# GpSimd writes the normalised rows of groups 1 to 8, list 2's pads are cleared earlier, and the kernel's top is reordered

**Trace summary.** One profiled execution on the slowest core, in us unless ns is written; L12 is line 12 of the kernel. 1 busy time (PEld: TensorE's weight loads), 2 busy tenths in 40 slices (PEclk: granted clock), 3 DMA queues, 4 the chain that ended last, 5 costly groups with the idle time before them and its releaser, 6 DMA issues.

```text
span 449.2 us, 11441 instructions
## 1 busy us (share of the span) xinstructions
PE 371.2 (83%) x2972; PEld 346.4 (77%) x2982; DVE 250.2 (56%) x981; ACT 232.7 (52%) x580; POOL 257.6 (57%) x284
## 2 busy tenths in 40 slices
PE   2779968878877768925999999993499999999991
PEld 1568857766765657925999999992499999999991
DVE  2589898998868757611544444442044444444441
ACT  1479957686754654412555555551155555555540
POOL 5113124757881067777777666665046665776663
PEclk9999999999966978976999999997599999999996
DMA  3254325545756325828988778836567776676610
GB/s 101 82 166 139 114 77 154 179 141 159 234 169 208 96 72 211 282 102 273 312 299 271 263 253 268 268 139 214 166 199 225 228 227 219 207 238 215 215 34 0
DMA packets 75547, 83.35 MB, mean 186 GB/s; under 512 B 10564, under 2 KB 60111, under 8 KB 75504
## 3 DMA queue, kind: packets, MB, share of 16 engines
q1 hardware_dynamic: 66032, 61.58, 44.5%
q0 software_dynamic: 9472, 21.26, 13.4%
HBM read 36.06 MB, written 28.94 MB: 145 GB/s over the span
## 4 chain that ended last, share of the span: by engine, by line
PE 47%; DVE 17%; issue 14%; POOL 9%; DMA 6%; SPq 4%; ACT 3%; POOLq 0%; DVEq 0%; ACTq 0%
PE bank L490 24%; PE bank L500 11%; POOL out_dram L1028 6%; PE bank L366 5%; DMA shared<-in_adj_dram 3%; DVE stats L675 2%; DVE h L685 2%; DVE R L731 2%; PE bank L412 2%; ACT R L549 2%; POOL sorted_rows L1006 2%; PE bank L414 2%; SPq L298 1%; PE bank L421 1%; DVE shared L708 1%
## 5 line engine op out<-in xcount | busy, mean ns | idle before, releaser
L490 PE MATMUL bank<-xT,w_t 128*128 128x128 f32 x1280 | 173.7, 280 | 2.8 <-issue 1.1
L490 PEld LDWEIGHTS bank<-xT,w_t 128*128 128x128 f32 x1280 | 159.8, 196 | 4.1 <-issue 4.0
L927 DVE TENSOR_TENSOR prob<-em,bank 128x256 f32<-128x256 f32 x160 | 67.4, 421 | 134.4 <-ACT em L619 99.2
L619 ACT ACTIVATE em<-bank 128x256 f32<-128x256 f32 x160 | 61.4, 385 | 110.9 <-PE bank L490 108.2
L1028 POOL DMA_INDIRECT out_dram<-R x80 | 78.6, 982 | 54.4 <-issue 31.1
L500 PE MATMUL bank<-W,prob 128*128 x640 | 98.1, 277 | 2.4 <-DVE prob L927 1.3
L1028 POOL DMA_INDIRECT sorted_rows<-R x80 | 78.7, 984 | 31.6 <-issue 29.6
L500 PEld LDWEIGHTS bank<-W,prob 128*128 128x128 f32 x640 | 84.5, 193 | 3.0 <-issue 3.0
L997 POOL TENSOR_TENSOR rstd<-var_eps,half_neg 128x4 f32<-128x4 f32 x32 | 32.4, 1022 | 80.4 <-DVE var_eps L691 80.2
L1006 POOL DMA_INDIRECT sorted_rows<-R,ROW x64 | 62.5, 977 | 18.6 <-issue 18.0
L366 PE MATMUL bank<-ident,R 128*128 128x128 f32 x224 | 37.7, 295 | 40.5 <-DMA R<-sorted_rows 25.3
(11 more groups left out here) (127 smaller groups left out, 375.9 us busy)
## 6 DMA issues: line engine op xcount, KB each, us to landing
R<-sorted_rows SPq DMA_DIRECT2D x160, 130.0 KB
w_t<-W SPq DMA_DIRECT2D x80, 256.0 KB, 2.4
W<-in_L_ffn_w_dram SPq DMA_DIRECT2D x48, 128.0 KB
sorted_rows<-pad SPq DMA_DIRECT2D x34, 130.0 KB, 3.6
R<-in_x_dram SPq DMA_DIRECT2D x16, 256.0 KB, 2.9
shared<-in_adj_dram SPq DMA_DIRECT2D x16, 256.0 KB, 3.6
sorted_rows<-R POOLq DMA_INDIRECT x80
out_dram<-R POOLq DMA_INDIRECT x80
```

The source lines that it names most:

```text
L490: ins = nc.tensor.matmul(H[k][:, m * P:(m + 1) * P], w_t[:, par, k, m * P:(m + 1) * P], xT[:, par, k * P:(k + 1) * P], start=True, stop=True)
L619: nc.scalar.activation(sil[:, k % 2, :], H[k][:, 0:HC * P], ACT.Silu).then_inc(silu_ready, 1)
L927: V.tensor_tensor(hidT[:, k, :], sil[:, k % 2, :], H[k][:, HC * P:2 * HC * P], ALU.mult).then_inc(hid_ready, 1)
```

**Timings so far.**

- median of 3 runs: 453.23 us (450.87 to 454.62)
- the profiled execution, its span: 450.98 us, 449.2 us
- busy: PE, DVE, ACT, POOL: 371.2, 250.2, 232.7, 257.6 us
- 14 to 60 us: busy PE, DVE, ACT: 41.21, 36.17, 35.22 of 46 us
- 60 to 125 us: busy PE, DVE, ACT: 51.32, 58.89, 44.25 of 65 us
- 190 to 207 us (into list 1's fifth quad): busy PE: 3.95 of 17 us
- 303 to 320 us (list 1 to list 2): busy PE: 4.29 of 17 us

**Computes.**

```python
def reference(x, adj, W, a, gate_w, gate_b, w1, w2, w3):
    h = layernorm(x)                                  # x: (64, 128, 128), f32
    Wh = einsum('bnd,fd->bnf', h, W)
    src, dst = Wh @ a[:128, 0], Wh @ a[128:, 0]
    e = src[:, :, None] + dst[:, None, :]
    e = where(e > 0, e, 0.2 * e)
    e = where(adj > 0, e, -9e15)
    x = x + einsum('bij,bjf->bif', softmax(e), Wh)
    y = layernorm(x)
    p, idx = top_k(softmax(y @ gate_w + gate_b), 2)   # 16 experts
    p = p / sum(p)
    for each row and each of its two experts:         # hidden size 256
        x += p * (silu(y @ w1[idx]) * (y @ w2[idx])) @ w3[idx]
    return x
```

**Modification.** GpSimd writes `h` of groups 1 to 8, between its first and its second root of an iteration; VectorE writes it for groups 0 and 9 to 15. Four dispatches move ahead of the last root (`16: 4`). List 2's pads are issued before list 1's fifth quad, no longer after list 1's last loads. At the top TensorE makes 12 products whose result nobody reads, ScalarE copies the three setup products, and the product that seeds the routing bank `RT` moves to the end of iteration 0.

```diff
+    MADE = range(1, 9)
+    WARM = 12
...
             load_up(3, 1)
-            for q in range(4, NQA):
-                load_up(q, q % 2)
+            for b in range(NE // QT):
+                clear_pads(1, b * QT, pad_in[1])
             sp.wait_ge(table_ready, 2)
...
             for q in (NQ, NQ + 1):
                 load_up(q, q % 2)
-            for b in range(NE // QT):
-                clear_pads(1, b * QT, pad_in[1])
             sp.wait_ge(pad_in[1], 16 * NE)
...
         def _(pe):
             TH, TP, TH2, E, WH, HP, LO, RT = bank
+            pe.wait_ge(const_steps, 7)
+            for _ in range(WARM):
+                nc.tensor.matmul(RT[:], ones_bf[:], ones_bf[:, 0:1].broadcast_to([P, GG * N]), start=True, stop=True)
...
-            nc.tensor.transpose(TH[:, 0:P], Wg[:], ident[:])
+            nc.tensor.transpose(TH2[:, 0:P], Wg[:], ident[:])
...
-            nc.tensor.matmul(RT[:], ident[:], h2T[:], start=True, stop=True).then_inc(r_seeded, 1)
-            pe.wait_ge(setup_v, 4)
...
                 if has(0):
-                    pe.wait_ge(h_ready, i + 1)
+                    if i in MADE:
+                        pe.wait_ge(h_made, i - MADE.start + 1)
+                    else:
+                        pe.wait_ge(h_ready, i + 1 - (len(MADE) if i >= MADE.stop else 0))
...
                 if has(0):
                     pe.wait_ge(hT_ready, i + 1)
+                    if i == 0:
+                        pe.wait_ge(setup_v, 4)
...
                     ins.then_inc(wh_done, 1)
+                if i == 0:
+                    nc.tensor.matmul(RT[:], ident[:], h2T[:], start=True, stop=True)
...
+            act.wait_ge(setup_p, 1)
+            for n, (dst, src) in enumerate(((dst_w, 2), (src_w, 1), (WgT, 0))):
+                nc.scalar.activation(dst[:], TH2[:, src * P:(src + 1) * P], ACT.Copy).then_inc(setup_v, 1)
             phases(iteration, choose, place, settle, lambda i: None)
...
             def iteration(i, par, has=lambda k: True, chosen=None):
-                if has(0):
+                if has(0) and i not in MADE:
                     dve.wait_ge(rstd1_ready, i + 1)
...
-            dve.wait_ge(setup_p, 1)
-            V.tensor_copy(WgT[:], TH[:, 0:P]).then_inc(setup_v, 1)
-            V.tensor_copy(src_w[:], TH[:, P:2 * P]).then_inc(setup_v, 1)
-            V.tensor_copy(dst_w[:], TH[:, 2 * P:3 * P]).then_inc(setup_v, 1)
             dve.wait_ge(const_steps, 18)
-            dve.wait_ge(r_seeded, 1)
...
+            def make_h(i):
+
+                par = i % 2
+                pool.wait_ge(rstd1_ready, i + 1)
+                if i >= 2:
+                    pool.wait_ge(h_turned, i - 1)
+                for t in range(GG):
+                    ins = g.tensor_scalar(h[:, par, t * D:(t + 1) * D], R[:, i * GG + t, D:2 * D], mv[:, 1 - par, t, 0:1],
+                                          rstd[:, 1 - par, t:t + 1], ALU.subtract, ALU.mult)
+                ins.then_inc(h_made, 1)
+
+            DISPATCHED = {8: 4, 9: 4, 10: 4, 11: 6, 12: 6, 13: 5, 14: 3, 16: 4}
             t = 0
             for i in range(-1, NI + 2):
                 if i + 1 < NI:
-                    root(var1_ready, rstd1_ready, i + 1, i % 2, 0, h_ready)
+                    root(var1_ready, rstd1_ready, i + 1, i % 2, 0, None)
+                    if i + 1 in MADE:
+                        make_h(i + 1)
                 if i >= 2:
                     root(var2_ready, rstd2_ready, i - 2, i % 2, GG, h2_ready)
```

More of the change, by code:

```diff
@@ L164, in gat_moe_kernel @@
         var2_ready, rstd2_ready = sem("var2_ready"), sem("rstd2_ready")
+        h_made = sem("h_made")
         h_ready, h_turned, hT_ready = sem("h_ready"), sem("h_turned"), sem("hT_ready")
@@ L173, in gat_moe_kernel @@
         a_steps, b_steps, t_steps = sem("a_steps"), sem("b_steps"), sem("t_steps")
-        r_seeded = sem("r_seeded")
         r_diff, r_exp = sem("r_diff"), sem("r_exp")
@@ L355, in _ @@
             pe.wait_ge(setup_v, 1)
-            nc.tensor.transpose(TH[:, 0:P], Wg[:], ident[:])
-            nc.tensor.matmul(TH[:, P:2 * P], Wg[:], a12b[:, 0, :], start=True, stop=True)
-            nc.tensor.matmul(TH[:, 2 * P:3 * P], Wg[:], a12b[:, 1, :], start=True, stop=True).then_inc(setup_p, 1)
+            nc.tensor.transpose(TH2[:, 0:P], Wg[:], ident[:])
+            nc.tensor.matmul(TH2[:, P:2 * P], Wg[:], a12b[:, 0, :], start=True, stop=True)
+            nc.tensor.matmul(TH2[:, 2 * P:3 * P], Wg[:], a12b[:, 1, :], start=True, stop=True).then_inc(setup_p, 1)
             Z = RT[:, 0:BT * NL * NE].rearrange("p (t c e) -> p t c e", c=NL, e=NE)
-            nc.tensor.matmul(RT[:], ident[:], h2T[:], start=True, stop=True).then_inc(r_seeded, 1)
-            pe.wait_ge(setup_v, 4)
             def turn(dst, src, last):
@@ L994, in root @@
                 pool.wait_ge(var, i + 1)
-                if i >= 2:
+                if i >= 2 and read is not None:
                     pool.wait_ge(read, i - 1)
+                if read is None and i >= 2 and i - 2 not in MADE:
+                    pool.wait_ge(h_ready, i - 1 - (len(MADE) if i - 2 >= MADE.stop else 0))
+                if read is None and i - 2 in MADE:
+                    pool.wait_ge(h_made, i - 2 - MADE.start + 1)
                 g.tensor_tensor(rstd[:, par, col:col + GG], var_eps[:, par, col:col + GG], half_neg[:], ALU.pow).then_inc(rstd_done, 1)
@@ L1007, in dispatch @@
                                         R[:, t, :], None).then_inc(dispatched_a if t < FIRST[EARLY] * GG else dispatched_b, 16)
-            DISPATCHED = {8: 4, 9: 4, 10: 4, 11: 6, 12: 6, 13: 5, 14: 3}
+            def make_h(i):
[8 more added lines that the diff above has]
+            DISPATCHED = {8: 4, 9: 4, 10: 4, 11: 6, 12: 6, 13: 5, 14: 3, 16: 4}
             t = 0
```

**Effect.** The edit cost 0.67% of the run time.

The kernel after took 454.54 us (median of 24 runs, 452.61 to 456.16) against 451.68 us before (24 runs, 449.42 to 454.62): ratio 1.0067, 95% interval 1.005 to 1.0085. It is slower by 0.7%. The profiled executions span 452.7 and 449.2 us.

A forecast was written before the change was run, and what follows sets the result against it. It saw four places with separate limits: TensorE waiting for VectorE at the top, VectorE and GpSimd's second root in groups 1 to 8, GpSimd's dispatches before list 1, the queue at list 2. 3 + 2 + 3 + 2 = 10, so 443 us, range 436 to 451.

The forecast's parts named there:

- the one on groups 1 to 8: Groups 1 to 8: VectorE sheds 1.12 us a group, 9 us in all; the later second root leaves 2 us gained.
- The price: GpSimd's `h`, groups 1 to 8: 0.3 to 0.56 us an operation, so the second root ends 1.2 to 2.2 us later.
- The other way that was named: Late second root stalls VectorE 2 us net in eight iterations, pads cancel list 1's gain: 457 us; no chance of its own.
- The top: Kernel's start, where TensorE waits for VectorE: group 0's normalising starts earlier, 3 us gained, nothing counted for a higher TensorE clock.
- The dispatches: Before list 1: four GpSimd dispatches, 5 us, fit into the 5.55 us idle gap ahead of its last root.
- the 3 us counted at list 1: List 1: gain counted for the four moved dispatches, 5 us, with moved pads on the queue ahead of the fifth quad.
- List 2: Start of list 2: without the pads' issue the sends end the wait, 2 us sooner.
- the other three terms: The forecast gains outside groups 1 to 8: top 3 us, list 1 3 us, list 2 2 us.

**Why the prediction was wrong.**

The forecast was 443 us (436 to 451), 10 us faster; the kernel came out 0.7% slower, 454.54 against 451.68 us.

**The main cause** is that GpSimd writes `h` ahead of its second root. VectorE's shift (minus the mean times that root) waits for it, and the next group's variance, which starts GpSimd's next first root, stands behind the shift in VectorE's order. So GpSimd's 3.12 us of `h` lie in a loop that closes once an iteration: in iterations without routing work it takes 9.08 us where it took 6.6 to 7.0, and VectorE waits 13.2 us for the second root between 29 and 82 us. With VectorE writing `h` again and the rest of the change kept, the kernel took 444.76 us; with GpSimd still writing it, but behind the second root, 445.92 us.

**The step that failed** is the one on groups 1 to 8. It booked VectorE's 1.12 us a group, 9 us in all, as a gain, let the second root end 1.2 to 2.2 us later, and went on: "That eats most of the 1.12 us in iterations without routing work. I count 2 us of the 9." From group 2's scores to group 9's the trace lost 9.0 us where 2 were to be won. Two things in it were wrong.

- The price. It was put at 0.3 to 0.56 us an operation, an estimate whose upper end is an operation at the kernel's top that multiplies by one constant and writes bfloat16; on float32 rows with two per-row scalars it is 0.79 us (788 to 934 ns over all 32), and `h` takes 3.12 us, not 1.2 to 2.2. VectorE does the same in 0.34 (median of the 64 operations before). A busy VectorE beside it does not explain the difference: group 1's `h`, at 12 us, ran mostly beside an idle VectorE and took 3.13 us. The Trainium skill, in "Trainium Architecture — The Big Picture", section "The five engines, in one table", has GpSimd at streaming elementwise work as 2 times slower than VectorE; the trace has 2.3 times. The Trainium skill, in "GPSIMD Engine Reference", section "4.1 Engine selection", has operations of one input at about line rate; for these 128-column operations the measurement decides otherwise, with 2.3 times VectorE's time with per-row scalars and 0.64 us with constants.
- The account. Taking 1.12 us from VectorE was booked as a gain, and the later second root as something that eats most of it. But before the change VectorE's 1.12 us of `h` ran beside the second root: by the time it came to the shift, the root was done (in the iteration at 42 us the root ended at 44.20 and the shift began at 44.90). Taken away, it leaves a wait in its place; put ahead of the root on GpSimd, it lengthens that wait. The loop is 5.99 us plus `h` (9.08 less 3.09), so at the forecast's own 1.2 to 2.2 us it comes to an estimated 7.2 to 8.2 us, no faster than the 6.6 to 7.0 of before. By this estimate no price in that band gains anything in an iteration without routing work.

The other way that was named, a late second root that stalls VectorE "by 2 us net in each of eight iterations", is what happened, but not in all eight. Groups 1 and 2 have no second root behind theirs. The iterations of groups 3 to 6 lost 10.05 us together, 2.5 each. Of the two with routing work, group 7's hid the root and gained 2.23 us; in group 8's VectorE still waited 2.18 us for it, and 1.21 us were lost. The forecast's figure for this way, "about 460 less the 3 of the top, 457 us", is not its own sum: eight times 2 us on 453 make 469, 466 less the 3.

**The top**, 3 us forecast, gave 3.73 by group 0's scores and 4.14 by group 1's. The first pair of score products took 1.12 us, where it took 2.07 before; nothing had been counted for that. None of the three changes at the top was run alone.

**The dispatches** moved into the gap as forecast: the last one gained 4.5 us on the attention stage. Of the 3 us counted at list 1, none came: the loads of its fifth quad start 6.03 us later than before, where the attention stage was 5.90 us late. The moved pads stand on the same queue ahead of the loads and end at 207.76 us, where the last dispatch had started at 200.77. The forecast took 2 us off the four dispatches' 5 for that; 11.73 us of issue, behind the weight loads at 194, cost all.

**List 2**, 2 us forecast, gave 2.85 us from the last send to the loads.

So the other three terms made about 7 us in the trace (4.14, 0 and 2.85) against 8 forecast. Less these, the 9.0 us lost between groups 2 and 9 leave a loss of 2; the other 1.5 us between the two traces arose between group 9's scores and list 1's fifth quad (2.0 us, of which 0.5 came back later) and were not followed. With VectorE writing `h` the rest of the change measured 7.8 us (444.76 against 452.6 us in the same comparison; 5.6 us by the spans of the two traces).

**What to carry to other kernels.**

An operation that a busy engine gives up is worth what the engine then does earlier, not its length: look up what the next instruction waits for, and whether the given-up work was hiding that wait. On the engine that takes it over, put it behind everything that others wait for sooner; here the same 3.12 us on GpSimd cost about 9 us of the kernel's time in one order (454.54 against 445.92 us) and nothing that could be told from noise in the other (445.92 against 444.76). Price an operation by one of the same types and operands on the same engine, and where transfers share a queue, charge an added one to whatever stands behind it.

**What the runs showed of the hardware.**

- GpSimd's 128x128 float32 operation with two per-row scalars took 0.79 us, with two constants 0.64 us, and VectorE's 0.34 us. At the top one operation with two constants, to bfloat16, took 0.29 us and one with a single constant 0.56 us, the second beside a busy VectorE. What makes up these differences stays open.
- Twelve dummy products of 512 columns took 5.30 us, 0.44 each, ahead of the first work of TensorE; the pair of products that starts group 0's scores then took 1.12 us rather than 2.07, while the profile's granted clock for the first 14 us is 1.00, the higher of its two levels (2.4 GHz), with and without them. The speed of these first products is seen in their lengths, not in that row.
